# Gated key weights in a home of their own, and the gated products of tile 0 placed earlier in the last batch

## What was changed

The key weights of the gated attention (a_wk, 512 KB) move to the place of the cross attention's raw weights and are loaded during batch 1, once those are split. The loads behind the last projection are then wq for the first unit, wg, wq for the second unit, wv, and after the mask the rest of wq; each product waits for its own load only. The layer norm of tile 0 is turned half a step or more earlier, k is made at the end of step 3, and the other products follow one or two places earlier than before; v and the third product of q come into steps 6 and 7, and the fourth product of q, which stood at the head of the gated stage, comes into the seam. Pieces of the cross attention's keys and values are dealt out in another order, and the second piece of a step goes behind the weighing. The mask is converted a step later. In the gated stage the maxima of unit 2 come ahead of the scaling of unit 1, the gates of tile 1 are copied ahead of the exponentials, and the third and fourth copies of q change engines.

```diff
@@ -47,10 +47,10 @@
 
 FIRST_EVENTS = {0: [("k", 1, 0), ("k", 1, 1), ("v", 0)], 1: [("v", 1), ("v", 2), ("k", 1, 2)], 2: [("k", 1, 3), ("v", 3), ("v", 4)],
                 3: [("v", 5), ("v", 6)]}
-EVENTS = {4: [("k", 0, 0), ("k", 0, 1), ("v", 0)], 5: [("v", 1)], 6: [("k", 0, 2), ("k", 0, 3)], 7: [("v", 2), ("k", 1, 0)],
+EVENTS = {4: [("k", 0, 0), ("k", 0, 1), ("v", 0)], 5: [("k", 0, 2)], 6: [("k", 0, 3), ("v", 1)], 7: [("v", 2), ("k", 1, 0)],
           8: [("k", 1, 1), ("k", 1, 2), ("k", 1, 3)], 9: [("v", 3)], 10: [("v", 4)], 11: [("v", 5), ("v", 6)]}
-LAST_EVENTS = {4: [("k", 0, 0), ("k", 0, 1), ("v", 0)], 5: [("v", 1), ("v", 2)], 6: [("k", 0, 2), ("k", 0, 3)],
-               7: [("k", 1, 0), ("k", 1, 1), ("k", 1, 2)], 8: [("k", 1, 3), ("v", 3), ("v", 4)], 9: [("v", 5)], 10: [("v", 6)]}
+LAST_EVENTS = {4: [("k", 0, 0), ("k", 0, 1), ("v", 0)], 5: [("k", 0, 2), ("v", 1)], 6: [("k", 0, 3), ("v", 2)],
+               7: [("k", 1, 0), ("k", 1, 1)], 8: [("k", 1, 2), ("v", 3)], 9: [("k", 1, 3), ("v", 4)], 10: [("v", 5), ("v", 6)]}
 HIGH_AT = {3: 1, 4: 2}
 FIRST_SPLITS = {2: ["high0"], 3: ["high1", "low0"], 4: ["low2", "low3"], 5: ["low4", "low5"]}
 FIRST_LOW_ON_VECTOR = (3, 1)
@@ -69,16 +69,16 @@
 
 HEADS_OUT_AT, NORM_SUMS_AT, NORM_AT = (0, 1), (1, 1), (2, 1)
 ZERO_AT, ROOT_AT, TWICE_AT = (3, 1), (2, 0), (4, 1)
-TURN_NORMED_AT, KEEP_NORMED_AT = (3, 0), (3, 0)
-FILL_AT = {(4, 0): [(0, 0), (0, 1)], (4, 1): [(1, 0), (1, 1)], (5, 1): [(2, 0), (2, 1)], (6, 1): [(3, 0), (3, 1)], (7, 0): [(4, 0), (4, 1)],
-           (ROUNDS, 2): [(5, 0)], (ROUNDS, 3): [(5, 1)]}
-KEEP_AT = {(4, 1): [0], (5, 1): [1], (6, 1): [2], (7, 0): [3], (ROUNDS, 1): [4], (ROUNDS, 3): [5]}
-GATES_AT, MASK_AT = (ROUNDS, 1), (5, 1)
+TURN_NORMED_AT, KEEP_NORMED_AT = (2, 1), (2, 1)
+FILL_AT = {(3, 1): [(0, 0), (0, 1)], (4, 0): [(1, 0), (1, 1)], (4, 1): [(2, 0), (2, 1)], (5, 1): [(3, 0), (3, 1)], (6, 1): [(4, 0), (4, 1)],
+           (7, 0): [(5, 0), (5, 1)], (ROUNDS, 2): [(6, 0)], (ROUNDS, 3): [(6, 1)]}
+KEEP_AT = {(3, 1): [0], (4, 1): [1, 2], (6, 1): [3], (7, 0): [4], (ROUNDS, 1): [5], (ROUNDS, 3): [6]}
+GATES_AT, MASK_AT = (ROUNDS, 1), (6, 1)
 
 FIRST_SCORES_AT, FIRST_TOPS_AT, FIRST_EXPS_AT, FIRST_SCALE_AT = {(7, 1): 0, (ROUNDS, 0): 1}, {(7, 1): 0, (ROUNDS, 1): 1}, {(ROUNDS, 0): 0, (ROUNDS, 1): 1}, (ROUNDS, 3)
 IN_HALVES = (UNITS - 2, UNITS - 1)
 
-REST = [6]
+REST = []
 FILL_AFTER = {1: [0, 1], 2: [2, 3, 4], 3: [5, 6]}
 PROJECTED = max(FILL_AFTER) + 1
 
@@ -171,6 +171,7 @@
     wk, wv = pair(early, "wk", [P, KC, D]), pair(early, "wv", [P, KC, D])
     raw_wk, raw_wv = sb(early, "raw_wk", [P, KC, D]), sb(early, "raw_wv", [P, KC, D])
     keep.when_projected = Region(keep.early_again.at, early.at)
+    keep.when_split = Region(early.at - 2 * 4 * KC * D, early.at)
     KT = sb(early, "KT", [P, KEYS_KEPT, ST, QS_PARTS, QR])
     keep.when_keys_used, keep.always = Region(keep.when_projected.end, early.at), Region(early.at, early.end)
     bias = sb(scored, "bias", [P, ROUNDS, NR, ST * QR])
@@ -475,10 +476,13 @@
                 turn_heads((n - KC - 1) // KC)
             if R >= NROUND - ROUNDS:
                 meanwhile(pe, R - NROUND + ROUNDS, 0)
-            for event in todo if R else todo[BEFORE_SCORES:]:
+            todo = todo if R else todo[BEFORE_SCORES:]
+            for event in todo[:1]:
                 project(*event)
             if g in (1, 2) and n:
                 weigh(n - 1, g - 1)
+            for event in todo[1:]:
+                project(*event)
             if R >= NROUND - ROUNDS:
                 meanwhile(pe, R - NROUND + ROUNDS, 1)
 
...
+    done = {"split": (w_step, 4), ...}
...
@@ -712,7 +716,7 @@
     x_all, CT, ident = keep.x_all, keep.heads, keep.ident
     projected, stacked, always, scored = keep.when_projected, keep.when_keys_used, keep.always, keep.scored_again
     where = [projected, scored]
-    wo_x, wk = sb(always, "wo_x", [P, KC, D]), sb(projected, "a_wk", [P, KC, KV * 2 * DH])
+    wo_x, wk = sb(always, "wo_x", [P, KC, D]), sb(keep.when_split, "a_wk", [P, KC, KV * 2 * DH])
     wv, wg = sb(projected, "a_wv", [P, KC, KV * DH]), sb(projected, "a_wg", [P, KC, NH * 3])
     wq, wo = sb(projected, "a_wq", [P, KC, NH * DH]), sb(scored, "a_wo", [P, QC, D])
     where_normed = [keep.late, scored]
@@ -737,9 +741,10 @@
     score_bank, turn_bank, fill_bank, out_bank, h_bank, wo_bank = bank[0:2], bank[2:4], bank[4:6], bank[6], bank[7], bank[7]
 
     FILLS = [("k", 0), ("q", 0), ("g", 0), ("q", 1), ("v", 0), ("q", 2), ("q", 3)]
-    ON_ACT = {("k", 0), ("q", 0), ("g", 0), ("v", 0), ("q", 2)}
-
-    w_loaded, wq_loaded, late_loaded = sem("a_w_loaded"), [sem(f"a_wq_loaded{i}") for i in range(2)], sem("a_late_loaded")
+    ON_ACT = {("k", 0), ("q", 0), ("g", 0), ("v", 0), ("q", 3)}
+
+    wk_loaded, wg_loaded, wv_loaded = sem("a_wk_loaded"), sem("a_wg_loaded"), sem("a_wv_loaded")
+    wq_loaded, late_loaded = [sem(f"a_wq_loaded{i}") for i in range(3)], sem("a_late_loaded")
     wo_x_loaded, wo_loaded, mask_ready, zeroed = sem("wo_x_loaded"), sem("wo_loaded"), sem("mask_ready"), sem("a_zeroed")
     h_filled, h_added = sem("h_filled"), sem("h_added")
     chain, std_ready, normed = sem("a_chain"), sem("a_std_ready"), sem("a_normed")
@@ -767,20 +772,22 @@
 
     def meanwhile_sync(sp, b):
         chunked = lambda ap: ap.rearrange("(k p) n -> p k n", p=P)
-        of_kv, rest = slice(0, GH * DH), slice(GH * DH, NH * DH)
+        of_kv, of_next, rest = slice(0, GH * DH), slice(GH * DH, 2 * GH * DH), slice(2 * GH * DH, NH * DH)
         if b == 1:
             sp.dma_start(wo_x[:, :, :], chunked(dram["wo_x"])).then_inc(wo_x_loaded, 16)
             sp.dma_start(at_last[:, :], dram["at_last"]).then_inc(late_loaded, 16)
+            sp.wait_ge(*cross["split"])
+            sp.dma_start(wk[:, :, :], chunked(dram["a_wk"])).then_inc(wk_loaded, 16)
         if b == B - 1:
 
             sp.wait_ge(*cross["projected"])
-            sp.dma_start(wk[:, :, :], chunked(dram["a_wk"])).then_inc(w_loaded, 16)
             sp.dma_start(wq[:, :, of_kv], chunked(dram["a_wq"])[:, :, of_kv]).then_inc(wq_loaded[0], 16)
-            sp.dma_start(wg[:, :, :], chunked(dram["a_wg"])).then_inc(w_loaded, 16)
-            sp.dma_start(wv[:, :, :], chunked(dram["a_wv"])).then_inc(w_loaded, 16)
+            sp.dma_start(wg[:, :, :], chunked(dram["a_wg"])).then_inc(wg_loaded, 16)
+            sp.dma_start(wq[:, :, of_next], chunked(dram["a_wq"])[:, :, of_next]).then_inc(wq_loaded[1], 16)
+            sp.dma_start(wv[:, :, :], chunked(dram["a_wv"])).then_inc(wv_loaded, 16)
             sp.wait_ge(*cross["keys"])
             sp.dma_start(raw_causal[:, :], dram["causal"]).then_inc(late_loaded, 16)
-            sp.dma_start(wq[:, :, rest], chunked(dram["a_wq"])[:, :, rest]).then_inc(wq_loaded[1], 16)
+            sp.dma_start(wq[:, :, rest], chunked(dram["a_wq"])[:, :, rest]).then_inc(wq_loaded[2], 16)
 
             sp.wait_ge(*cross["summed"])
             sp.dma_start(wo[:, :, :], chunked(dram["a_wo"])).then_inc(wo_loaded, 16)
@@ -840,10 +847,13 @@
         if part == 0:
             if n == 0:
                 pe.wait_ge(xT_kept, j + 1)
-                pe.wait_ge(w_loaded, 3 * 16)
-            if kind == "q" and i < 2:
+                pe.wait_ge(wk_loaded, 16)
+            if kind == "q" and i < 3:
                 pe.wait_ge(wq_loaded[i], 16)
+            if kind == "g":
+                pe.wait_ge(wg_loaded, 16)
             if kind == "v":
+                pe.wait_ge(wv_loaded, 16)
                 pe.wait_ge(twice_ready, j + 1)
 
             if (j, n) == (0, 0):
@@ -1124,8 +1134,8 @@
         for i in REST:
             if FILLS[i] not in ON_ACT:
                 keep_on_vector(dve, 0, i)
+        tops(dve, 2)
         scale(dve, 1)
-        tops(dve, 2)
         for n in range(1, UNITS + 2):
             if n + 1 < UNITS:
                 if n + 1 == KV:
@@ -1178,11 +1188,14 @@
                 exponentials(act, n + 2, 0)
             if 1 < n <= UNITS:
                 keep_out(act, n - 1)
+            early = [i for i in FILL_AFTER.get(n, []) if FILLS[i][0] == "g"]
+            for i in early:
+                keep_on_scalar(act, 1, i)
             if n + 2 < UNITS:
                 for part in range(1 if PROJECTED <= n else 0, 2):
                     exponentials(act, n + 2, part)
             for i in FILL_AFTER.get(n, []) if n > 1 else []:
-                if FILLS[i] in ON_ACT:
+                if FILLS[i] in ON_ACT and i not in early:
                     keep_on_scalar(act, 1, i)
             meanwhile(act, n)
```

(2 more changed lines are left out.)

## The program it belongs to

```python
def reference(x, ctx_1024, bias, ...):
    # cross attention: 16 heads of 16, 64 queries on 1601 keys for each batch, bias added to the logits
    ...
    # gated attention: 32 heads of 64 on 4 key/value heads, sequences of 64
    q = (x @ Wq).reshape(Bx, Tx, H, D).transpose(0, 2, 1, 3)
    k = (x @ Wk).reshape(Bx, Tx, HKV, D).transpose(0, 2, 1, 3)
    v = (x @ Wv).reshape(Bx, Tx, HKV, D).transpose(0, 2, 1, 3)
    g = jax.nn.sigmoid((x @ Wg).reshape(Bx, Tx, H, 3))
    ...
    o = o_swa * gate(g_swa) + o_cmp * gate(g_cmp) + o_slc * gate(g_slc)
    return o.transpose(0, 2, 1, 3).reshape(Bx, Tx, H * D) @ Wo
    # router and 8 experts: 256 -> 1024 -> 256, weighted sum of the two best
    ...
```

## Where the time went without the edit

| what | value |
|---|---|
| time, median of three | 339.42 us |
| the profiled execution's own time | 342.01 us |
| its span (slowest core, core 7) | 340.4 us |
| spans of the eight cores | 334.3 to 340.4 us |
| busy, TensorE / VectorE / ScalarE | 303.9 / 254.7 / 221.1 us |
| granted TensorE clock, core 7, 160 to 166 us | 0.50 |
| VectorE busy from 160 to 173 us, core 2 (span 334.3 us) | 5.78 + 6.76 us |
| VectorE busy from 160 to 173 us, core 7 (span 340.4 us) | 5.66 + 0.57 us |

### Its profile

The page is one execution under the profiler, slowest core; times in us unless marked ns, Lnnn a source line. Parts: engine busy times, 40 slices in busy tenths (PEclk is TensorE's granted clock), DMA queues, the critical chain, the costliest instruction groups (busy, mean ns, idle before and its releaser), DMA issues.

```text
span 340.4 us, 9827 instructions; the slowest of 8 cores (334.3 to 340.4 us)
## 1 busy us (share of the span) xinstructions
PE 303.9 (89%) x3848; PEld 258.5 (76%) x3848; DVE 254.7 (75%) x618; ACT 221.1 (65%) x644; POOL 83.6 (25%) x299
## 2 busy tenths in 40 slices
PE   0787979998989899994699987999999999999996
PEld 0665757776757677771677876888899999999996
DVE  1638897999989996999478665375277699898852
ACT  1627878688888796866357566655448975785350
POOL 1013675267725772336113000000000000000000
PEclk9999979999999999997599999999999899999999
DMA  7991983033003210008600591034337755453000
GB/s 166 300 316 71 232 205 94 6 91 105 4 2 94 54 51 3 2 3 163 223 2 3 149 312 44 1 104 145 125 112 260 241 190 193 175 208 110 2 0 31
DMA packets 22509, 39.07 MB, mean 115 GB/s; under 512 B 2880, under 2 KB 17344, under 8 KB 22336
## 3 DMA queue, kind: packets, MB, share of 16 engines
q1 hardware_dynamic: 21760, 38.19, 37.5%
q10 hardware_dynamic: 704, 0.27, 0.4%
HBM read 38.19 MB, written 0.26 MB: 113 GB/s over the span
## 4 chain that ended last, share of the span: by engine, by line
PE 43%; DVE 5%; ACT 3%; issue 2%; POOL 0%; ACTq 0%
PE bank L1422 12%; PE bank L1383 12%; PE bank L924 4%; PE bank L859 3%; DVE A L1078 2%; PE bank L1365 2%; ACT A L1054 2%; PE bank L1405 2%; PE bank L911 2%; PE bank L886 2%; PE bank L863 1%; PE bank L409 1%; PE bank L442 1%; PE bank L900 1%; ACT probs L549 1%
## 5 line engine op out<-in xcount | busy, mean ns | idle before, releaser
L549 ACT ACTIVATE probs<-probs,neg_max 128x416 f32<-128x416 f32 x128 | 81.1, 636 | 35.3 <-POOL neg_max L341 35.3
L611 DVE CUSTOM_DVE_ANT_0 probs<-bank,bias 128x416 f32<-128x416 f32 x128 | 67.8, 585 | 11.2 <-PE bank L409 10.3
L626 DVE STREAM_TRANSPOSE PT<-probs 128x832 f32<-128x832 f32 x64 | 65.9, 1032 | 4.6 <-PE bank L427 3.5
L409 PE MATMUL bank<-KT,QM 32*32 32x416 f32 x1024 | 33.1, 542 | 12.5 <-DVE top L611 9.9
L331 POOL COPY by_quarter<-top 32x4 f32<-32x4 f32 x128 | 22.7, 177 | 55.1 <-issue 43.1
L1463 ACT ACTIVATE h_raw<-bank,b 128x256 f32<-128x256 f32 x56 | 25.1, 533 | 16.1 <-PE bank L1383 16.1
L1282 DVE TENSOR_TENSOR w_low<-raw_w,w_high 128x2048 fp32r<-128x2048 f32 x14 | 32.0, 2288 | 1.0 <-ACT w_high L1439 0.7
L1383 PE MATMUL bank<-allT_high,w_high 128*128 128x256 f32 x112 | 31.7, 283 | 0.0
L1422 PE MATMUL bank<-w_high,hT_high 128*128 128x256 f32 x112 | 31.7, 283 | 0.0
L1422 PE MATMUL bank<-w_low,hT_high 128*128 128x256 f32 x112 | 31.6, 282 | 0.0
L1422 PE MATMUL bank<-w_high,hT_low 128*128 128x256 f32 x112 | 31.6, 282 | 0.0
(11 more groups left out here) (147 smaller groups left out, 729.8 us busy)
## 6 DMA issues: line engine op xcount, KB each, us to landing
raw_w<-in_w SPq DMA_DIRECT2D x16, 1024.0 KB, 8.0
bias<-in_bias SPq DMA_DIRECT2D x8, 832.0 KB, 11.9
raw_c<-in_ctxT SPq DMA_DIRECT2D x8, 384.0 KB, 5.0
a_wo<-in_a_wo SPq DMA_DIRECT2D x1, 2048.0 KB, 14.2
raw_c<-in_ctxT SPq DMA_DIRECT2D x8, 225.0 KB, 3.8
raw_c<-in_ctxT SPq DMA_DIRECT2D x8, 192.0 KB, 4.3
a_wq<-in_a_wq SPq DMA_DIRECT2D x1, 1536.0 KB, 13.8
b<-in_b SPq DMA_DIRECT2D x1, 1024.0 KB, 4.9
```

Of the source, the lines that this page charges most:

```text
L409: last = nc.tensor.matmul(score_bank[r][a * QR:(a + 1) * QR, 0:ST * QR], QM[rows, c, b, h2, at:at + QR], keys_of(n)[rows, :, a, :], start= ...
L549: nc.scalar.activation(probs[R % 2][:, r, :], probs[R % 2][:, r, :], ACT.Exp, bias=neg_max[R % 2][:, r:r + 1], accum_out=total[:, R % TOTA ...
L611: nc.vector.tensor_tensor_reduce(probs[R % 2][:, r, :], score_bank[r][:, 0:ST * QR], bias[:, R % ROUNDS, r, :], 1.0, LOWEST, ALU.add, ALU. ...
L626: nc.vector.transpose(PT[:, slot_of(R) // 2, slot_of(R) % 2, parts, :].rearrange("p r q -> p (r q)"), probs[R % 2][:, parts, :].rearrange( ...
```

## Expected

The prediction took VectorE to bound the last cross-attention batch up to the change's place, and TensorE the gated stage's chain of waits. 339.4 - 5.4 - 2.7 - 0.5 - 0.5 = 330.3 us, stated as 331.0 us, range 327.5 to 335.0.

## Timing with the edit

Run time went down by 2.9%.

The kernel takes 330.24 us after the change (median of four runs, 329.87 to 330.79), against 339.55 us before (median of four, among them the three of the table ahead); the ratio is 0.971, 95% interval 0.965 to 0.977. The profiled execution has a span of 328.1 us, on core 4. The spans of the cores lie closer than before (in the earlier trace rows core 7 had 340.4 and core 2 had 334.3 us).

The account below looks back on a forecast made before the run.

Parts of the forecast that it names:

- the stall: Last cross-attention batch: TensorE waits 4.15 us for weights ahead of the gated key product, VectorE idles 6.43 us; minus 5.4 us.
- the two waits of the gated stage: Gated stage: TensorE's 0.92 us for unit 2's scaled probabilities and 1.81 us for the gate copy go; minus 2.7 us.
- The reason given for the stall: Last cross-attention batch: key weights leave the queue, first q weights load first, each product waits separately; most of 6.43 us goes.
- The 1 us that was kept back for weights that land late: Stall in the last cross-attention batch: about 1 us stays for loads that still come late on the worst core.
- the fourth q product: Head of the gated stage: it leaves for the seam, but tile 1's norm on VectorE holds there; only 0.5 us counted.
- The 0.5 us for the copy of a q product: Gated stage: VectorE waited 4.79 us for the last q product before scaling unit 5; taking the third instead gives 0.5 us.
- The way to end slower: Last batch: more projection delays first q weights, TensorE at low clock; 8 us stall, gated gain lost, 341 us; slower 0.04.

## Looking back

### Why the forecast of 331.0 us held, and which of its steps missed

The forecast was 331.0 us, in a range of 327.5 to 335.0, from a sum of 330.3; 330.24 us was measured. The two main terms, the stall and the two waits of the gated stage, held in kind. The reason given for the stall, one small term and one thing left out missed. That the total came so close is in part luck, as said further below.

- The stall, forecast minus 5.4 us. Right in kind: in the last batch of the cross attention TensorE waited for weights with the next scores behind it in order, and VectorE with it. The stretch around it shrank from 42.66 us on the slowest core of before to 36.3 us on every core. It was worth 6.35 us there and 3.4 us in the median of the cores. The 1 us that was kept back for weights that land late was not spent in the profiled execution: VectorE has no wait for TensorE in that part, though the first q product did wait for its weights on two cores (0.38 and 1.81 us).
- Why the stall went: this step missed. The forecast took the key weights out of the queue, with the q weights first in their place, as what had to be done, and named the separate waits beside it without a price. But in the kernel before, on its slowest core, the key weights had landed 7 us before the key product began; that product waited for one semaphore with the value weights, which landed last. With the three waits separated and no weight moved, the stretch took 37.2 us in the median (39.73 before) and 37.5 at most (42.66 before); the early load on top of it gave 36.9. The Trainium skill, DMA: Bandwidth & Descriptors, section Queues, rings and completion order, says that completion is not in the order of issue; core 5 before agrees, where the gate weights, issued third, landed at 157.5 us and the q weights, issued second, at 158.1 us. It is one more reason for a wait of its own for each load.
- The rest of the stall comes with the low clock. With separate waits alone, TensorE idled for 2.88 us in the step before, then the key product took 3.4 to 3.6 us on seven cores, and VectorE waited 0.5 to 1.6 us on them. The Trainium skill, TensorE: Matmul & The Clock Gate, section What's actually happening, names two levels for the clock gate, 1.2 and 2.4 GHz; the rows agree, as the same 16 matmuls took 3.75 us at a granted clock of 0.50 and 1.95 to 2.05 us at 1.00. In the whole change the key product stands in that gap and takes 2.05 us, at a granted clock of 1.00. But it is not this that shortened the stretch. With the key weights early, the separate waits and the new order of the pieces, and every product in its old place, the idle time was 2.29 us, VectorE waited 0.52 us at most, and the stretch took 36.10 us in the median; with the products moved as well, but for the fourth of q, it took 36.06 us. Earlier places took 0.2 us off the slowest core (36.28 to 36.08) and nothing off the median.
- Left out of the sum: the order of the key and value pieces. The forecast counted it only as a risk (more projection ahead of the weight loads). It is worth 1.96 us ahead of the stall: batch 1 from 36.56 to 35.65 us, batch 2 from 38.38 to 38.03, the start of the last batch from 11.53 to 10.83. With that order alone these stretches come within 0.03 us. It gives no faster kernel by itself (341.96 and 342.45 us, beside 341.14), since the stretch with the stall grew to as much as 43.25 us. With the stall removed as well the kernel took 335.29 us, and the stretch with the stall is another 0.8 us shorter than with the old order (36.10 against 36.89 us).
- The gated stage, forecast minus 2.7 us for two waits of TensorE, minus 0.5 for the fourth q product and minus 0.5 for the third copied in its place, 3.7 in sum: minus 4.2 us on every core. Both waits, 0.92 and 1.81 us, went. With the fourth q product put back at the head of the stage, the stage took 0.83 us more and the stretch before it 0.27 us less, 0.56 us in sum, as forecast.
- The 0.5 us for the copy of a q product missed. They were read from 4.79 us that VectorE waited for it. But TensorE had no wait behind its v product in the kernel before either, so this wait lay off the path: from the start of the v product to the experts' norm the slowest core took 22.75 us before and 22.53 us after, 0.2 us less for all edits together. Another 0.2 us went between the first key product and the v product, and 0.25 us ahead of the key product; no run isolates what gave these 0.7 us.
- The two edits behind the two waits are not simply additive. With the maxima of unit 2 put back alone the stage took 1.43 us more; with the copy of the gates put back alone it took 2.4 us more on two cores and 4.1 us on six, since a wait of 2.1 us was followed by the low clock on those six.

The main cause, then, is in three parts. The slowest core lost a stall of 6.4 us, 5.1 of them with the separate waits alone: TensorE had stood still for 4.15 us ahead of the key product, which waited for the value weights on a shared semaphore, and had then run at the low clock, with VectorE idle for 6.43 us. On all cores 4.2 us went in the gated stage, 2.7 of them two waits of TensorE. The order of the pieces gave 2.0 us. In the timed medians the whole is 9.3 us. The summed median stretches give 10.5 us and the two slowest cores 12.3, because the profiled execution of before ran at 342.01 us, above its kernel's median, and because the start and batch 0 scatter by some microseconds from core to core.

Here lies the luck. The terms of the sum come to 9.1 us; in the stretches of the two slowest cores the stall, the gated stage and the left-out order come to 12.5 us (6.35, 4.22 and 1.96). But the stall was read from an execution of 342.01 us and taken off a median of 339.4 us, and from there the kernel came down by 9.3 us. What the sum left out and what its base lacked were of like size.

The way to end slower was that the q weights come too late behind more projection. It is real, but small. The loads were issued 3.15 us behind the norm of tile 0 on core 4, where before they were issued 0.39 us behind it on core 7. In the 32 timelines of cores with the products in their new places (the whole change and three kernels with one edit of it undone) the first q product waited for its weights in 13, from 0.23 to 1.82 us. In twelve of them VectorE lost nothing by it. In one, behind a wait of 1.82 us, the product took 3.01 us at a granted clock of 0.68, VectorE waited 1.65 us and the stretch took 37.93 us instead of 36.3.

### What to carry to other kernels

A product that waits for a semaphore shared by several loads waits for the last of them; compare the landing of each load with the start of its reader before moving any buffer. An engine that runs in order and waits delays everything behind it, so a gain upstream of such a wait is lost until the wait itself is gone: mend the wait first. Before pricing a wait, see whether anybody waits behind it: VectorE's longest wait of the gated stage, 4.79 us, held nobody up. A ready product put into a gap of TensorE of 2 to 3 us kept the clock here on every core, but the time it gave was 0.2 us at most, as VectorE set the pace.

### What the runs showed of the hardware that was not expected

The same idle time of TensorE does not always cost the clock. Behind 2.88 us the key product or the scores ahead of it ran at the low clock on all eight cores, behind 2.29 us on five of eight, and behind waits of 2.11 to 2.16 us in the gated stage the clock fell on six cores and stayed on two. Behind the 1.81 us of the kernel before it stayed: the v product took 1.97 us on all eight cores. But behind a wait of 1.82 us for the q weights it fell once (a granted clock of 0.68 from 160.0 to 163.2 us), and behind one of 1.81 us in the same place of another run it did not. Where it fell in the gated stage, a wait of 2.1 us cost 4.1 us.

The same loads, issued within a few microseconds of each other on all cores, landed after quite different times: the value weights after 5.4 us on cores 0 and 2, 6.0 us on core 5 and 8.3 to 11.3 us on the others. Core 7, with the longest, was the slowest core.
